# A mixture of experts on one core: GpSimd's index chain one block deeper, the token fetch put behind TensorE's transposition, the residual rows gathered behind the scatter

**Trace summary.** The page is one execution under the profiler, slowest core; times in us unless marked ns, Lnnn a source line. Parts: engine busy times, 40 slices in busy tenths (PEclk is TensorE's granted clock), DMA queues, the critical chain, the costliest instruction groups (busy, mean ns, idle before and its releaser), DMA issues. The chain is left out here.

```text
span 5199.2 us, 89417 instructions
## 1 busy us (share of the span) xinstructions
PE 4146.8 (80%) x25462; PEld 3778.9 (73%) x25463; DVE 2677.2 (51%) x9521; ACT 870.8 (17%) x2703; POOL 3438.1 (66%) x3718
## 2 busy tenths in 40 slices
PE   0477777777777777758988889899899998689998
PEld 0467766666767776758888888888888888377776
DVE  7433333333333333355676676666666676634444
ACT  2001000010000000011222222222222222511111
POOL 0577777777777777757777777777777776044443
PEclk9867777777777777769999999999999999799999
DMA  7444444444444444434555544545545555122111
GB/s 213 131 116 118 118 118 118 118 118 118 118 118 118 118 118 118 118 85 119 147 149 148 152 146 144 153 145 146 153 144 148 148 147 147 47 86 67 66 66 65
DMA packets 363720, 641.03 MB, mean 123 GB/s; under 512 B 105821, under 2 KB 233053, under 8 KB 363533
## 3 DMA queue, kind: packets, MB, share of 16 engines
q0 software_dynamic: 171648, 468.64, 31.4%
q1 hardware_dynamic: 184357, 157.61, 9.8%
q10 hardware_dynamic: 7632, 13.77, 0.7%
HBM read 550.18 MB, written 89.52 MB: 123 GB/s over the span
## 5 line engine op out<-in xcount | busy, mean ns | idle before, releaser
L394 PEld LDWEIGHTS sums<-sel,rows 128*128 128x128 f32 x13312 | 1883.0, 221 | 768.4 <-DMA rows<-xn,idx 426.7
L394 PE MATMUL sums<-sel,rows 128*128 128x64 f32 x13312 | 1887.6, 304 | 674.2 <-DMA rows<-xn,idx 319.9
L448 POOL DMA_INDIRECT rows<-xn,idx x1664 | 1578.1, 948 | 642.9 <-issue 632.8
L448 POOL DMA_INDIRECT rows<-h,idx x1664 | 1586.9, 954 | 572.4 <-issue 524.4
L402 DVE TENSOR_SCALAR sel<-cols,rel_now,wgt_now 128x64 f32<-128x64 f32 x3360 | 779.5, 336 | 7.8
L408 DVE TENSOR_TENSOR agg<-agg,sums 128x128 f32 x832 | 240.1, 289 | 783.7 <-issue 615.3
L600 DVE TENSOR_TENSOR pre<-z,b_g 128x256 f32<-128x256 f32 x98 | 41.6, 424 | 530.7 <-PE z L595 530.7
L1816 PE MATMUL y_ps<-w,e_hidden 128*128 128x256 f32 x1248 | 286.6, 389 | 0.0
L1804 PE MATMUL e_hidden_ps<-tokens_t,w 128*128 128x256 f32 x1248 | 278.2, 381 | 0.9 <-ACT tokens_t L1828 0.9
L977 PE MATMUL hidden_ps<-xt,w 128*128 128x128 f32 x1664 | 265.5, 282 | 16.4 <-ACT msg_t L1098 16.2
L1816 PEld LDWEIGHTS y_ps<-w,e_hidden 128*128 128x128 f32 x1248 | 242.2, 197 | 33.3
(11 more groups left out here) (225 smaller groups left out, 4735.8 us busy)
## 6 DMA issues: line engine op xcount, KB each, us to landing
rows<-xn,idx POOLq DMA_INDIRECT x1664
rows<-h,idx POOLq DMA_INDIRECT x1664
w<-in_ffn_w SPq DMA_DIRECT2D x16, 1024.0 KB, 7.4
tile<-xn SPq DMA_DIRECT2D x105, 128.0 KB
ln_rows<-in_x SPq DMA_DIRECT2D x52, 256.0 KB
xn<-ln_normed ACTq DMA_DIRECT2D x52, 256.0 KB, 4.4
kv_tile<-xn SPq DMA_DIRECT2D x104, 128.0 KB
mix<-result SPq DMA_DIRECT2D x104, 128.0 KB
```

The costliest lines, as they stand in the source:

```text
L394: last = nc.tensor.matmul(sums[:, g, h, :], rows[:, u, k, h * P:(h + 1) * P], sel[:, u, k, :], start=(c == 0), stop=(c == GROUP - 1))
L448: nc.gpsimd.indirect_dma_start(out=rows[:, u, k, :], out_offset=None, in_=source, in_offset=bass.IndirectOffsetOnAxis(ap=idx[:, u, k:k + 1 ...
```

**Old kernel.**

| | us |
|---|---|
| median of 3 runs | 5204.59 |
| lowest and highest | 5203.95, 5213.59 |
| the profiled execution, its time | 5200.88 |
| the profiled execution, its span | 5199.2 |
| first transposition of the experts, start | 4554.98 |
| last `y` products, start (block 38) | 5177.50 |

**Reference program.**

```python
xn = _layernorm(x)
x = x + gnn(xn, ...) + mix(xn, ...)          # two graph layers over 212500 edges, linear attention
x = x + ffn(_layernorm(x), ...)

def ffn(h, gate_w, gate_b, w1, b1, w2, b2):  # 12500 tokens, D 256, F 1024, 8 experts, top 1
    ...
    pos = (cumsum(one_hot) * one_hot).sum(-1) - 1
    kept = pos < C                           # C = ceil(1.25 T / E)
    buf[idx, pos] = x                        # an expert's tokens, in order
    hmid = relu(einsum('ecd,edf->ecf', buf, w1) + b1)
    ybuf = einsum('ecf,efd->ecd', hmid, w2) + b2
    y_tok = ybuf[idx, pos] * (prb * kept)
    return nan_to_num(y_tok, nan=0.0, posinf=10000.0, neginf=-10000.0)
```

**Modification.** The chain of row numbers gets one more stage, `last_i`, between `fetch_i` and `next_i`, and all four copies stand in `pass_on`, which no longer waits on `turned`. The wait on `turned` stands in `fetch` now, behind the copies. In `move(n)` the scatter comes first, now of block n-3 (`target_i`), and the gather of the residual rows behind it, for block n-2 (`next_i`). The loop's body ends with two more waits, on the landing of that gather and of the tokens. To match, `result_ready` begins at 2, `finish(n)` waits for one `out_free` more, the end has one more `pass_on` and `move`, and `zeros` is set by VectorE instead of GpSimd.

```diff
--- before.py
+++ after.py
@@ -1669,6 +1669,7 @@
         zeros = sb("y_zeros", [P, TT, D])
         prob = sb("prob_now", [P, TT])
         fetch_i = sb("fetch_i", [P, TT], I32)
+        last_i = sb("last_i", [P, TT], I32)
         next_i = sb("next_i", [P, TT], I32)
         target_i = sb("target_i", [P, TT], I32)
         turn_ps = ps("e_turn_ps", KD * TB).rearrange("p (k n) -> p k n", k=KD)
@@ -1694,6 +1695,7 @@
         out_scattered = sem("out_scattered")
         out_free = sem("out_free")
         setup = sem("experts_setup")
+        zeros_set = sem("zeros_set")
 
         def bounds(engine, e):
             return [engine.value_load(m.blocks[0:1, bass.ds(e, 1), k], min_val=0, max_val=NE * ROWS // TB)
@@ -1719,14 +1721,19 @@
         with nc.Block("experts") as block:
             @block.gpsimd
             def _(pool):
-                def pass_on(n):
+                def pass_on(n, of):
 
                     nc.gpsimd.tensor_copy(target_i[:, :], next_i[:, :]).then_inc(indices, 1)
-                    wait_apart(pool, indices, 3 * n + 1, m.pool_passed)
-                    nc.gpsimd.tensor_copy(next_i[:, :], fetch_i[:, :]).then_inc(indices, 1)
-                    wait_apart(pool, indices, 3 * n + 2, m.pool_passed)
-
-                def fetch():
+                    wait_apart(pool, indices, 4 * n + 1, m.pool_passed)
+                    nc.gpsimd.tensor_copy(next_i[:, :], last_i[:, :]).then_inc(indices, 1)
+                    wait_apart(pool, indices, 4 * n + 2, m.pool_passed)
+                    nc.gpsimd.tensor_copy(last_i[:, :], fetch_i[:, :]).then_inc(indices, 1)
+                    wait_apart(pool, indices, 4 * n + 3, m.pool_passed)
+                    nc.gpsimd.tensor_copy(fetch_i[:, :], of).then_inc(indices, 1)
+                    wait_apart(pool, indices, 4 * n + 4, m.pool_passed)
+
+                def fetch(n):
+                    wait_apart(pool, turned, n + 1, m.pool_passed)
                     for tt in range(TT):
                         nc.gpsimd.indirect_dma_start(
                             out=tokens[:, tt, :], out_offset=None, in_=m.xf,
@@ -1735,30 +1742,28 @@
 
                 def move(n):
 
-                    for tt in range(TT):
-                        nc.gpsimd.indirect_dma_start(
-                            out=x2[:, tt, :], out_offset=None, in_=m.x2,
-                            in_offset=bass.IndirectOffsetOnAxis(ap=target_i[:, tt:tt + 1], axis=0)
-                        ).then_inc(x2_gathered, 16)
                     wait_apart(pool, result_ready, n + 1, m.pool_passed)
                     for tt in range(TT):
                         nc.gpsimd.indirect_dma_start(
                             out=m.out, out_offset=bass.IndirectOffsetOnAxis(ap=target_i[:, tt:tt + 1], axis=0),
                             in_=result[:, tt, :], in_offset=None).then_inc(out_scattered, 16)
+                    for tt in range(TT):
+                        nc.gpsimd.indirect_dma_start(
+                            out=x2[:, tt, :], out_offset=None, in_=m.x2,
+                            in_offset=bass.IndirectOffsetOnAxis(ap=next_i[:, tt:tt + 1], axis=0)
+                        ).then_inc(x2_gathered, 16)
                     pool.wait_ge(out_scattered, (n + 1) * (16 * TT))
                     pool.sem_inc(out_free, 1)
+                    wait_apart(pool, x2_gathered, (n + 1) * (16 * TT), m.pool_passed)
 
                 def block_of(e, u, ii, n, first):
-                    wait_apart(pool, turned, n + 1, m.pool_passed)
-                    pass_on(n)
-                    nc.gpsimd.tensor_copy(fetch_i[:, :], slots_of(m.slot_i, e, n, first)).then_inc(indices, 1)
-                    wait_apart(pool, indices, 3 * n + 3, m.pool_passed)
-                    fetch()
+                    pass_on(n, slots_of(m.slot_i, e, n, first))
+                    fetch(n)
                     move(n)
-
-                nc.gpsimd.tensor_copy(fetch_i[:, :], m.spare_i[:, 0:TT]).then_inc(setup, 1)
-                nc.gpsimd.tensor_copy(next_i[:, :], m.spare_i[:, 0:TT]).then_inc(setup, 1)
-                nc.gpsimd.memset(zeros[:, :, :], 0.0).then_inc(setup, 1)
+                    wait_apart(pool, tokens_loaded, (n + 1) * (16 * TT), m.pool_passed)
+
+                for of in (fetch_i, last_i, next_i):
+                    nc.gpsimd.tensor_copy(of[:, :], m.spare_i[:, 0:TT]).then_inc(setup, 1)
                 pool.wait_ge(setup, 3)
                 pool.sem_inc(m.pool_passed, 1)
                 with pool.Fori(0, NE // 2) as ii:
@@ -1766,14 +1771,14 @@
                         blocks_of(pool, ii, u, block_of)
 
                 first, end = bounds(pool, NE - 1)
-                wait_apart(pool, turned, end + 1, m.pool_passed)
-                pass_on(end)
-                nc.gpsimd.tensor_copy(fetch_i[:, :], m.spare_i[:, 0:TT]).then_inc(indices, 1)
-                wait_apart(pool, indices, 3 * end + 3, m.pool_passed)
-                fetch()
+                pass_on(end, m.spare_i[:, 0:TT])
+                fetch(end)
                 move(end)
-                pass_on(end + 1)
+                wait_apart(pool, tokens_loaded, (end + 1) * (16 * TT), m.pool_passed)
+                pass_on(end + 1, m.spare_i[:, 0:TT])
                 move(end + 1)
+                pass_on(end + 2, m.spare_i[:, 0:TT])
+                move(end + 2)
 
             @block.sync
             def _(sp):
@@ -1841,7 +1846,7 @@
             def _(dve):
                 def finish(n):
 
-                    wait_apart(dve, out_free, n + 1, m.passed)
+                    wait_apart(dve, out_free, n + 2, m.passed)
                     wait_apart(dve, y_scaled, (n + 1) * TT, m.passed)
 
                     now = result[:, :, :]
@@ -1878,10 +1883,11 @@
                         last.then_inc(y_scaled, 1)
 
                 dve.sem_inc(y_taken, TT)
-                dve.wait_ge(setup, 3)
+                nc.vector.memset(result[:, :, :], 0.0).then_inc(result_ready, 2)
+                nc.vector.memset(zeros[:, :, :], 0.0).then_inc(zeros_set, 1)
+                nc.vector.memset(scaled[:, :, :], 0.0).then_inc(y_scaled, TT)
+                dve.wait_ge(zeros_set, 1)
                 dve.sem_inc(m.passed, 1)
-                nc.vector.memset(scaled[:, :, :], 0.0).then_inc(y_scaled, TT)
-                nc.vector.memset(result[:, :, :], 0.0).then_inc(result_ready, 1)
                 each(dve, block_of)
                 first, end = bounds(dve, NE - 1)
                 finish(end)
```

**After the run.** Change in run time: -1.1%.

| | before | after |
|---|---|---|
| median | 5204.27 us (4 runs) | 5143.6 us (4 runs) |
| ratio, 95% interval | | 0.9889, 0.9877 to 0.9900 |
| span of the profiled execution | 5199.2 | 5146.3 |
| first transposition of the experts, start | 4554.98 | 4562.98 |
| from it to the last `y` products (block 38) | 622.5 | 558.8 |

The change gained 60.7 us by the medians, where 66.6 were forecast (5138.0 against a measured 5143.6). The rows of the table say where: the blocks gave 63.7 us and the end took 2.8 back, 60.9 together.

The account below looks back on a forecast made before the run. TensorE nearly the bound, waiting for tokens fetched late by GpSimd's order: 37 blocks × 14.25 + 7.34 = 534.6 instead of 603.8 (-69.2), first block +0.3, end +2.3: -66.6, from 5204.59 to 5138.0 us; range 5130 to 5158, 82%.

Parts of the forecast that it names:

- What bounds the kernel, the block's price: TensorE over blocks 1 to 37: nearly the bound, 14.25 us a block without a wait, 69.2 us of waits and echo.
- The rival of the clock: TensorE without pauses might be granted a lower clock, 0.95, over 527 us: +26 us, 5164 us; chance 6%.
- Why the tokens came late: GpSimd's order holds the token fetch behind scatter, landing and copies, issuing it 5.3 us before the transposition wants its data.
- The timing in the block: From block start t on TensorE: scatters at t+12.39 and t+13.69, fetch at t+22.6, GpSimd waiting 1.4 us for VectorE.
- the one on slow landings: GpSimd's transfers: a landing of 6.5 us at most costs 3.7 once, caught up at 1.4 to 2 us a block.
- the 8.7 us: Token fetch's spare time: landed at t+26.7, next transposition due at t+35.4; now it comes 0 to 3.5 us late.
- its circle of 12.3: GpSimd's pass of issues, landing and copies without a wait for any engine: 12.3 us, under the block's 14.25.
- the first block at +0.3: Block 1: the fetch follows a longer circle of GpSimd alone and comes 0.3 us late, between 0 and 1.
- The end: After block 38's y starts: residual wait gone, -0.6; two gathers and a landing behind the last scatter, +2.9; together +2.3.
- GpSimd did not become the bound: Rival: each of GpSimd's six issues takes 1.45 us instead of 0.98, circle 15.2 us, time 5173 us; chance 6%.
- the slower case: Rival: port lock stops GpSimd for VectorE's whole finish, 4.0 us a block, circle 16.3 us, time 5214 us; chance 3%.
- The 0.4 us in which the prediction saw the trace agree: A GpSimd gather issued beside VectorE's finish took 1.36 us where the one before took 0.95; agrees with the lock in kind.

Follow-up runs that it names:

- the version with the short end: Changed kernel whose last pass copies only the scatter's row numbers and gathers no residual rows; median 5144.3 us (its kernel before 5208.7), end 21.5 us against 24.5.

**Why the prediction was right, and where it was off.**

**What bounds the kernel, the block's price.** Right to the digit: 37 blocks at 14.25 us, but for one; the clock stayed at its upper level through 495 us without a pause. The rival of the clock is out, and the 0.95 of the dense stages cannot be what a long busy stretch alone brings: this one is as long and busier.

**Why the tokens came late.** Right in the main. With the fetch behind the scatter again, more than half of the gain is lost, and with the wait for the transposition moved alone nothing changes. Two things are off. The fetch at 4982.23 goes out 2.4 us before the transposition wants its data (4977.68 + 6.91 = 4984.59), and not 5.3: with 5.3 there would have been no wait, and the trace has one of 1.57 us at 4986.32. And GpSimd's order was not alone: without the weight loads the kernel before loses some 22 us less of the 69.2, which the prediction gave to the order as a whole.

**The timing in the block.** The fetch at t+8.3 against t+8.4, the scatter at t+12.4. GpSimd's idle time at the scatter was forecast at 1.4 us a block; it is 0.67 in the steady block, and in most blocks nothing, since GpSimd is still catching up there.

**The step that failed** is the one on slow landings: "a slow landing costs 3.7 once and is caught up", "leaves the 8.7 untouched". In the steady state that holds, and the later five loads cost TensorE nothing. But the 8.7 us (8.4 in the steady block) are a lead that GpSimd has to build up. It starts with none, its circle of 12.3 gains 2 us a block on 14.25, the first two experts have two blocks and one, so that two changes of expert take the lead away again, and then the first weight load makes a landing of 2.7 us one of 6.6. I put the first block at +0.3 and nothing for those behind it. Measured: block 2 with 4.67 us, block 1 with 0.7 (from F to the hidden layer of block 1, 19.45 against 18.75).

**The end** was forecast at +2.3 and was +2.8. The timeline of it, VectorE's last add, the last scatter and the last gather:

```profile
5134.87 0.69 DVE L1864 TENSOR_TENSOR y_result<-y_result,x_of_tokens 128x512 f32<-128x512 f32 x1 [0.22 <-DVE y_result L1860]
...
5136.62 1.01 POOL L1747 DMA_INDIRECT out<-y_result,target_i  x1 [1.01 <-POOL fetch_i L1732]
...
5140.53 0.96 POOL L1751 DMA_INDIRECT x_of_tokens<-x,next_i  x1 [0.30 <-DMA out<-y_result,target_i]
```

The add no longer waits for the residual rows and came at Y+13.1 (Y is the start of the last `y` products) where it stood at Y+13.5, so -0.4 and not -0.6; and the scatter at 5136.62 was released by the fourth copy, 0.2 us later than with a single copy (Y+14.8 against Y+14.6 in the version with the short end). So the first of the two last scatters came 0.24 us earlier than before, and not 0.6; and from the second one to the end of the span there were 8.37 us where there had been 5.32, 3.05 more and not 2.9. Those are the 0.5 us that were missing.

The sum: -69.2 + 0.7 + 4.7 + 2.8 = -61.0, against -60.9 in the two columns and -60.7 by the medians. Of the 5.7 us between forecast and result, 4.7 are the collision at block 2.

**The rivals.** GpSimd did not become the bound, though 0.8 of its 1.9 us of cover were gone. Issues and copies of GpSimd are long beside VectorE's finish and short without it. An issue was lengthened by 0.45 us at most in 80 (1409 ns against 957), far from the standstill through the whole finish on which the slower case hung. The lock of the ports that the Trainium skill describes ("SBUF — State Buffer", section "SBUF: two separate sides") shows only in small. It would have the scalar operations at the head of the finish keep GpSimd from its issue, and these cost an issue little: one of the kernel before with both of them beside it took 0.98 us (at 4599.00), another 1.21 (at 4855.74), with part of the two-input operation behind them; and once it was VectorE's scalar operation that was held, 0.66 us instead of 0.42 beside an issue (at 4759.23). The 0.4 us in which the prediction saw the trace agree fell beside the two-input operation and a masked copy, and not beside the scalar ones, as did the issues of 1.38 and 1.41 us above. By the section, VectorE instructions with two inputs from SBUF block only GpSimd operations that read it. The copies fit that: they reach 0.7 us beside the masked copies. An issue reads its row numbers from SBUF too; whether that is what holds it up no run here shows, and some issues with a whole masked copy beside them were not held up (0.97 us at 4668.24).

**What to carry to other kernels.**

Where one engine issues transfers for several stages of a pipeline, write down for each the time it could go out and the time it does; what stands ahead of it in the stream and belongs to another stage is its price, and one more stage of depth can take that away for a few small copies. Much of what it buys is room for transfers that land late. A lead between engines is not there at the start: count the first passes one by one, with the bulk transfers that fall into them. Compare versions by the stage that was changed, from its first instruction on, where the stages ahead of it wander by more than the effect.

**What the runs showed of the hardware that was not expected.**

- A GpSimd copy of 128x2 elements takes 0.18 us alone, up to 0.75 us beside VectorE's masked copies and two-input operations, and up to 0.46 us beside its scalar operations; its mean in the kernel after is 346 ns for `next_i` and 185 ns with the masks taken out.
- An indirect gather of 128 rows of 1 KB lands in 2.7 us (median) and in up to 6.9 us while 2 MB of weights arrive; the scatter's landing of 2.4 us went up to 6.6.
- TensorE's pause of 3.11 us at block 2 of the kernel after was followed by a transposition of 1.12 us instead of 0.60 and a `y` of 7.99 instead of 7.07 us, 1.4 us on top of the wait, at a granted clock of 0.57 from 4606 to 4610. Its pause of 1.11 us at block 1 was followed by nothing of the kind.
- The stages ahead of the experts, with unchanged code, ended (F) between 4554.5 and 4567.1 us in eleven profiled executions.
